# Experts two batches behind the attention, with the high parts of their tiles made by ScalarE

### What is the reference?

```python
xn = _layernorm(x)
# attention, 16 heads; features of q and k: [1, q/2, q (x) q / (4 sqrt 2)]
qk  = jnp.tril(jnp.einsum('bhsd,bhtd->bhst', q, k))
qkv = jnp.einsum('bhst,bhtv->bhsv', qk, v)
denom = jnp.einsum('bhsd,bhsd->bhs', q, jnp.cumsum(k, axis=2))
out = (qkv / (denom[..., None] + EPS)) @ Wo
# experts: 8 of 64 hidden, the best 2 of each token, and a shared one of 128 hidden
scores = sigmoid(xf @ gate_w.T + lb_bias)
topw, topi = jax.lax.top_k(scores, 2); topw = topw / (topw.sum(-1) + 1e-08)
for e in range(8):
    m = topi == e
    wmean = (topw * m).sum() / max(m.sum(), 1)      # over all tokens of all batches
    out += where(m.any(-1), mlp_e(xf) * wmean, 0)
out += shared_mlp(x)
```

### What does the change do?

The experts that stand beside the attention of batch i are those of batch i - 2 (`LAG = 2`), not i - 1. Stage 1 so has no experts, stage 2 those of batch 0, and two stages without attention stand at the end. Transposes and routing are spread over stages 0 and 1, and DVE makes the choices of the experts in stage 1. Each batch has its own place for the attention's sums in DRAM. The high part of every expert tile is made by ACT (`hidden_hi`), between its squares; DVE does the next tile's product before a tile's low part. The masks of the first batch's high and low parts after the fact are gone, and mean weights are multiplied into the down weights as they are split.

```diff
+LAG = 2
...
-        sums_d = scratch("sums", [DV + 1, H, S])
+        sums_d = scratch("sums", [NB, DV + 1, H, S])
...
+            def hidden_hi(b, j):
+                act.wait_ge(hid_ready, b * TILES + j + 1)
+                nc.scalar.activation(hid_hi[:, j, :], sil[:, j % 2, :], ACT.Copy).then_inc(hid_hi_ready, 1)
+
+            def section_of(i, attend, project, k):
+                p, f, n = i - 1, i - LAG, i + 1
...
                 elif k == 1:
                     squares()
+                    hidden_hi(f, 0)
                     if attend:
-                        sums_out_of_psum(f, 3)
+                        sums_out_of_psum(p, 3)
...
                 elif k == 3:
                     if attend:
                         square(i, 2 * k)
+                        hidden_hi(f, 1)
+                        silu(f, 2)
                         square(i, 2 * k + 1)
...
                 elif k == 4:
                     squares()
                     if attend:
+                        hidden_hi(f, 2)
                         sums_out_of_psum(i, 0)
                 elif k == 5:
-                    squares()
+                    if attend:
+                        square(i, 2 * k)
+                        hidden_hi(f, 3)
+                        square(i, 2 * k + 1)
                     silu(f, 4)
...
                 elif k == 6:
-                    squares()
                     if attend:
+                        square(i, 2 * k)
+                        hidden_hi(f, 4)
+                        square(i, 2 * k + 1)
                         sums_out_of_psum(i, 1)
...
+                def hidden(j):
+                    if not by_act:
+                        product(f, j)
+                        parts(f, j, False)
+                    else:
+                        if j == 0:
+                            product(f, 0)
+                        if j < TILES - 1:
+                            product(f, j + 1)
+                        parts(f, j, True)
+
+                hidden(0)
+                hidden(1)
...
+                if first:
+                    route_weights()
+                    route_weight_sums()
+                hidden(2)
+                hidden(3)
+                hidden(4)
...
             iteration(0, True, False, True)
-            iteration(1, True, True, True)
-            with pe.Fori(2, NB - 1) as i:
+            iteration(1, True, False, True)
+            iteration(2, True, True, True)
+            with pe.Fori(3, NB - 1) as i:
                 iteration(i, True, True, True)
             iteration(NB - 1, True, True, False)
             iteration(NB, False, True, False)
+            iteration(NB + 1, False, True, False)
```

More of the change, by code:

```diff
@@ L50 @@
 W_PIECES = 4
[L51 removed]
+W_SLOTS = (9, 11, 13, 15)
+LAG = 2
 SECTIONS = SLOTS // 2
@@ L193, in tile_bank, with choices_bank @@
             return B_P[t][:]
+        def choices_bank(part):
+            return (ps_x[2], ps_x[0])[part]
         def rows_of_group(g):
@@ L246, in iteration @@
             def iteration(i, attend, experts, project):
-                f, n = i - 1, i + 1
-                if attend and experts:
+                p, f, n = i - 1, i - LAG, i + 1
+                one, two = (isinstance(i, int) and i == k for k in (1, 2))
+                if attend:
                     stacks(i, 1)
-                if experts:
[L251 to L267, removed]
@@ L273, in iteration @@
+                if experts:
                     sp.wait_ge(recip_ready, f + 1)
@@ L278, in iteration @@
                     sp.dma_start(rec[:], recip_d.unsqueeze(1).to_broadcast([H, DV, S])).then_inc(rec_in, 16)
-                if attend and experts:
+                    if not isinstance(f, int) or f > 0:
+                        sp.wait_ge(y_ready, f)
+                        sp.sem_inc(turns, 1)
+                    for c in range(PIECES):
+                        sp.dma_start(rows_of_piece(xres, c), piece_of(x, f, c)).then_inc(xres_in, 16)
+                if two:
+                    store_choices(1)
+                if experts and not (isinstance(f, int) and f == NB - 1):
                     sp.wait_ge(hid_masked, f * (TILES - 1) + TILES - 1)
                     sp.sem_inc(turns, 1)
-                    if isinstance(i, int) and i == 1:
-                        sp.wait_ge(lo_masked, TILES - 1)
-                    load_chosen(i)
+                    load_chosen(f + 1)
                 if project:
                     stacks(n, 0)
+                if one:
+                    store_choices(0)
+                    load_chosen(0)
                 if experts:
@@ L523, in beside_first, with choices_out @@
                     last_chunk(15)
-                elif k == 8:
-                    logits_out(1)
+                elif k == 1:
+                    sums_out_of_psum(0, 3)
+                    quad_out(2)
+                elif k == 2:
+                    logits_out(2)
+                elif k == 3:
                     transposed(12)
                     transposed(13)
-                    quad_out(2)
-                    first_sigmoids()
+                    v_out(1)
+                elif k == 4:
+                    sums_out_of_psum(1, 0)
                     transposed(14)
                     transposed(15)
-                elif k == 9:
[L533 to L540, removed]
+                elif k == 5:
+                    qk_hi(2, 0)
+                    qk_hi(2, 1)
+                    quad_out(3)
+                elif k == 6:
+                    logits_out(3)
+                    sums_out_of_psum(1, 1)
+                elif k == 7:
+                    qk_hi(2, 2)
+                    qk_hi(2, 3)
+                elif k == 8:
+                    choices_out(0)
+                elif k == 9:
+                    sums_out_of_psum(1, 2)
+            def choices_out(part):
+                act.wait_ge(selT_ps, part + 1)
+                quads = slice(part * QUADS // HALVES, (part + 1) * QUADS // HALVES)
+                nc.scalar.activation(selT[:, quads].rearrange("p q n -> p (q n)"), choices_bank(part)[:, 0:S // HALVES],
+                                     ACT.Copy).then_inc(selT_ready, 1)
+            def hidden_hi(b, j):
+                act.wait_ge(hid_ready, b * TILES + j + 1)
+                nc.scalar.activation(hid_hi[:, j, :], sil[:, j % 2, :], ACT.Copy).then_inc(hid_hi_ready, 1)
+            def section_of(i, attend, project, k):
+                p, f, n = i - 1, i - LAG, i + 1
                 def squares():
@@ L551, in section_of @@
                     squares()
+                    hidden_hi(f, 0)
                     if attend:
-                        sums_out_of_psum(f, 3)
+                        sums_out_of_psum(p, 3)
                 elif k == 2:
                     squares()
[L556 to L559, removed]
+                    if isinstance(i, int) and i == LAG:
+                        choices_out(1)
                     silu(f, 1)
@@ L596, in iteration @@
             def iteration(i, attend, experts, project):
-                first, final = (isinstance(i, int) and i == k for k in (0, NB))
-                if final:
+                if isinstance(i, int) and i == NB:
                     sums_out_of_psum(i - 1, 3)
                 for k in range(SECTIONS):
-                    if first:
+                    if experts:
+                        section_of(i, attend, project, k)
+                    else:
                         square(i, 2 * k)
                         square(i, 2 * k + 1)
-                        beside_first(k)
-                    else:
-                        section_of(i, attend, experts, project, k)
+                        (beside_first, beside_second)[i](k)
             act.wait_ge(const_step, 1)
@@ L781, in best, with first, second @@
                     step(nc.vector.tensor_tensor(one, r, b3(top), ALU.is_equal), route_step)
[L783 to L788, removed]
-                    r.rearrange("p (b c) e -> p b c e", c=NC), 1.0, None, ALU.mult).then_inc(sel_ready, 1)
+                def first():
+                    if h == 0:
+                        dve.wait_ge(scores_e, 1)
+                    else:
+                        dve.wait_ge(logits_ready, QUADS)
+                    dve.wait_ge(consts, 3)
+                    best(best1, first_one)
+                def second():
+                    step(nc.vector.scalar_tensor_tensor(sc, first_one, -4.0, sc, ALU.mult, ALU.add), route_step)
+                    best(best2, second_one)
+                    step(nc.vector.tensor_tensor(r, first_one, second_one, ALU.add), route_step)
+                    nc.vector.tensor_scalar(
+                        sel[:, h * NB // HALVES:(h + 1) * NB // HALVES].rearrange("p b e c -> p b c e"),
+                        r.rearrange("p (b c) e -> p b c e", c=NC), 1.0, None, ALU.mult).then_inc(sel_ready, 1)
+                return first, second
             def wide(t):
@@ L818, in mean_weights @@
```

(124 more changed lines are left out.)

276 lines of the change are left out of this document (126 added, 150 removed).

### Where does the old version spend its time?

One profiled execution on the slowest core, in us unless ns is written; L12 is line 12 of the kernel. 1 busy time (PEld: TensorE's weight loads), 2 busy tenths in 40 slices (PEclk: granted clock), 3 DMA queues, 4 the chain that ended last, 5 costly groups with the idle time before them and its releaser, 6 DMA issues.

```text
span 615.6 us, 14083 instructions
## 1 busy us (share of the span) xinstructions
PE 576.4 (94%) x4332; PEld 341.4 (55%) x4332; DVE 421.6 (68%) x770; ACT 452.1 (73%) x593; POOL 242.0 (39%) x479
## 2 busy tenths in 40 slices
PE   9768885999999999999999999999999999999983
PEld 4434463565665555565656566555556665656541
DVE  7995879575766757675757576675867576756664
ACT  6688955487878878787878787887878787887820
POOL 1353426144444344434434434434343443433500
PEclk9888979799999999999999999999999999999997
DMA  3960422465656554545556565555454555656241
GB/s 123 335 196 3 142 63 62 127 164 157 156 175 153 152 165 100 193 101 162 142 161 163 160 156 175 146 148 165 99 185 109 155 160 155 157 171 157 73 73 36
DMA packets 119586, 87.29 MB, mean 142 GB/s; under 512 B 77776, under 2 KB 88400, under 8 KB 118992
## 3 DMA queue, kind: packets, MB, share of 16 engines
q1 hardware_dynamic: 119568, 87.07, 51.7%
HBM read 27.14 MB, written 9.57 MB: 60 GB/s over the span
## 4 chain that ended last, share of the span: by engine, by line
PE 78%; DVE 9%; issue 7%; ACT 4%; DMA 1%; SPq 0%; ACTq 0%; POOL 0%; DVEq 0%; POOLq 0%
PE ps_av L1063 23%; PE ps_s L1035 15%; PE ps_x L1079 9%; PE ps_x L1015 9%; PE ps_x L1017 7%; PE ps_x L1016 7%; PE ps_x L1084 3%; PE ps_x L1096 2%; PE ps_av L976 2%; ACT sil L463 1%; ACT wts L446 1%; DMA xnT<-in_x 1%; DVE sil L738 1%; DVE hid_hi L742 1%; PE ps_x L988 1%
## 5 line engine op out<-in xcount | busy, mean ns | idle before, releaser
L446 ACT ACTIVATE wts<-ps_s 128x1024 f32<-128x1024 f32 x320 | 311.9, 1025 | 50.4 <-PE ps_s L1035 48.3
L341 POOL TENSOR_SCALAR_AFFINE_SELECT wts<-wts 128x256 f32<-128x256 f32 x256 | 129.8, 530 | 162.6 <-ACT wts L446 162.6
L1063 PE MATMUL ps_av<-wts,v_padded 128*10 128x512 f32 (+3 forms) x2048 | 151.3, 436 | 0.8 <-ACT raw_sums L453 0.8
L1035 PE MATMUL ps_s<-q_stack,k_stack 64*128 64x512 f32 (+3 forms) x1024 | 123.4, 348 | 4.6 <-ACT wts L446 2.6
L1035 PEld LDWEIGHTS ps_s<-q_stack,k_stack 64*128 64x128 f32 x1024 | 79.3, 187 | 71.2 <-issue 46.7
L337 POOL TENSOR_SCALAR_AFFINE_SELECT wts<-wts 128x256 f32<-128x256 f32 x128 | 54.8, 428 | 139.2 <-ACT wts L446 138.6
L1063 PEld LDWEIGHTS ps_av<-wts,v_padded 128*10 128x10 f32 x2048 | 50.9, 92 | 88.5 <-issue 81.8
L1015 PE MATMUL ps_x<-xa_hi,w_hi 128*128 128x512 f32 x176 | 78.3, 445 | 4.9 <-DVE cum L893 3.3
L453 ACT ACTIVATE raw_sums<-ps_av 128x512 f32<-128x512 f32 x64 | 38.3, 599 | 58.7 <-PE ps_av L1063 57.6
L727 DVE TENSOR_TENSOR sil<-sil,chosen 128x512 f32<-128x512 f32 x60 | 44.6, 743 | 47.3 <-ACT sil L463 47.3
L1017 PE MATMUL ps_x<-xa_lo,w_hi 128*128 128x512 f32 x176 | 70.0, 398 | 0.0
(11 more groups left out here) (155 smaller groups left out, 656.6 us busy)
## 6 DMA issues: line engine op xcount, KB each, us to landing
q_stack<-qk_parts SPq DMA_DIRECT2D x96, 256.0 KB, 2.5
k_stack<-qk_parts SPq DMA_DIRECT2D x96, 256.0 KB, 2.7
chosen<-choices SPq DMA_DIRECT2D x32, 256.0 KB, 4.4
sums<-raw_sums SPq DMA_DIRECT2D x64, 72.0 KB
xres<-in_x SPq DMA_DIRECT2D x64, 64.0 KB, 2.2
num<-sums SPq DMA_DIRECT2D x16, 256.0 KB, 3.4
rec<-recip SPq DMA_DIRECT2D x16, 256.0 KB, 3.5
out<-y SPq DMA_DIRECT2D x64, 64.0 KB, 1.9
```

The costliest lines, as they stand in the source:

```text
L341: nc.gpsimd.affine_select(out=v, in_=v, pattern=[[0, 2], [1, P]], **keep).then_inc(masked, 1)
L446: nc.scalar.activation(wts[:, g % 2, j, :], ps_s[:, u % 2, :], ACT.Square, bias=1.0, scale=0.25).then_inc(squares_ready, 1)
L1035: last = nc.tensor.matmul(ps_s[:, u % 2, a * S + lo:a * S + lo + S - key * P], k_st[rows, 2 * g + k, key * P:(key + 1) * P], q_st[rows, 2 ...
L1063: last = nc.tensor.matmul(ps_av[32 * j:32 * j + VCOLS, key * P:S], vp[:, key, g * GROUP + j, :], w, start=(n == 0), stop=(n == 3))
```

### What were the times without the change?

| | before |
|---|---|
| time, median of 3 | 617.15 us |
| time of the profiled execution | 617.29 us |
| its span | 615.6 us |
| PE busy | 576.4 us (94%) |
| ACT busy | 452.1 us (73%) |
| DVE busy | 421.6 us (68%) |
| POOL busy | 242.0 us (39%) |
| mean granted clock of PE | 0.968 |
| start of the first and of the last transposition of an output tile (`y`) | 118.3 us, 610.1 us |

### Faster or slower?

Change in run time: +4.3%.

The changed kernel took 643.71 us (median of 4, 641.91 to 645.40) against 617.01 us before. The ratio is 1.043, with a 95% interval of 1.040 to 1.046: 26.7 us slower.

What follows compares the result with a forecast made beforehand. The prediction took TensorE (PE) to bound the middle, busy 32.85 of 33 us, so only the ends could move. It summed -23 + 4 + 12 + 1 = -6 to 611 us, 8 times in 10 between 603 and 619.

Steps and rivals of the forecast that it cites:

- a shorter first two stages: Start of the kernel: batch 1's attention no longer shares its stage with batch 0's experts, and fewer transposes; gains about 23 us.
- routing work moved into the first stage with experts: First stage with experts: the routing's weights give DVE some 9 us more beside its 22; costs 4 us.
- the tail: End of the kernel: one added stage of experts without attention, partly offset by a shorter last stage; loses 12 us.
- the loop: Repeated middle stages: ACT gets five copies of 0.5 us, so PE may wait 0.1 us a stage, 1 us in all.
- strongest way to slower: Middle stages: squares late behind the added copies, 0.8 us in each of 14, 11 us, 621 us; slower overall given 0.22.
- The extra stage of experts alone: End of the kernel: five tiles at about 2.2 us, 11 us, with output and start 16 us more.
- the last stage was to be 4 us shorter: Last stage of experts: saves 4 us by shorter tiles and by sums that are long in.
- the steady stages could get no shorter: Fourteen middle stages of 33.25 us: the change takes no work from PE, so they can't get shorter.

### Why was the prediction wrong?

Predicted were 611 us (603 to 619), as -23 for a shorter first two stages, +4 for routing work moved into the first stage with experts, +12 for the tail, +1 for the loop. Measured were 643.7 us. The direction was wrong, and each of these four terms was too hopeful.

**The main cause** of the measured outcome is the new handling of the expert tiles: the high parts copied by ACT, and the next tile's product taken before a tile's low part. With the distance of two batches and none of that handling the kernel took 623.5 us against 616.7 before; with it 643.7 us. So some 20 of the 27 us come from the handling and about 7 us, net, from the distance. (The two profiled executions differ by only 17.3 us up to the last tile: 14.3 in the twelve steady stages, 1.3 in stage 15, 2.5 in the tail and -0.8 in the head. The one with the distance alone was 3.5 us above its median.)

**The loop, forecast +0.1 us a stage, 1 us in all.** This step failed worst: that the copies added to ACT would make PE wait only a little. A steady stage grew from 33.47 to 34.67 us, 15.7 us in all with stage 15. The step saw the full clock and PE's 32.85 of 33 us and took ACT's 7 us of idle time in a stage for room. But ACT works in order, and what counts is when it reaches what PE waits for: its squares, and the last tile's gate activation, which frees the PSUM bank of the next projection. Start of that activation, counted from the stage's output transposition, PE's wait for it in that stage, and the length of a steady stage:

| kernel | last gate activation | PE waits for it | steady stage |
|---|---|---|---|
| distance alone, DVE makes all parts | +20.36 us | 0.15 us | 33.48 us |
| and only the last tile's copy on ACT | +20.36 us | 0.15 us | 33.50 us |
| all copies on ACT, tile 2's a square earlier | +20.88 us | 0.66 us | 34.00 us |
| product ahead, no copies | +21.41 us | none; 0.57 us for squares | 34.59 us |
| all copies on ACT, tile by tile | +21.48 us | 1.04 us | 34.59 us |
| the changed kernel | +21.53 us | 1.02 us | 34.67 us |

Where the copies are on ACT, each 0.1 us of that activation is 0.1 us of the stage: there was no slack for it, as PE already waited 0.15 us for it before. With the product ahead and no copies the stage is as long by another way, through late squares, and the activation is late as a consequence. In the changed kernel both act. ACT sits 1.23 us for DVE's low part, which leaves it 0.67 us late at the first sums out of PSUM (+18.73 instead of +18.06 us), and tile 3's copy behind them adds the 0.50 us more that bring the gate activation to +21.53 us.

The prediction's strongest way to slower was that squares come late behind the added copies, at 0.8 us a stage and 621 us in all. With the copies alone it was not so: PE waited no longer for squares (8.8 us over the span, 8.5 without copies), but 13.9 instead of 1.8 us before products that need a bank freed by a gate activation, and the stage grew by 1.1 us. Late squares came from DVE's new order.

**DVE's new order was not priced at all.** The prediction has no term for taking the next tile's product first. With two buffers of `sil` it has a price: with it, and without any copy on ACT, ACT sat 0.94 and 1.69 us for DVE's low parts, and the kernel took 644.7 us, as much as the whole change. In the changed kernel the same wait is 1.23 us.

**The tail, forecast +12 us, was +18.1 us.** Two terms were mis-sized, if the tail is split as here. The extra stage of experts alone was counted at 16 us and cost 19.3 (24.71 us, of which the 5.4 us of the last sums, 583.90 to 589.29 us, stood there before as well). And the last stage was to be 4 us shorter and was 1.2 us shorter (19.59 us against 26.17 - 5.39 = 20.78). A tile was to take 2.2 us there. The chain that ended last of the changed kernel, for one tile:

```profile
603.13 0.70 DVE sil L786
...
603.86 0.70 DVE sil L797
...
604.58 0.61 ACT hid_hi L581
...
605.24 0.61 ACT sil L475
605.85 0.02 issue
605.87 0.70 DVE sil L786
```

That is 2.74 us from mask to mask (603.13 to 605.87), where the kernel before took 2.51 us (594.15 to 596.66): product, copy on ACT and the gate activation behind that copy stand in a row, and the high part on DVE, at 0.44 us in the kernel before, had been the cheaper place. With DVE making the parts tile by tile the two stages of experts alone were 2.5 us shorter. The other 15.6 us of the tail are the price of the distance itself.

**The head, forecast -23 and +4, was -6.7 us.** Stage 1 ended (its third sums out of PSUM) at 103.50 us instead of 120.63, so 17.1 us earlier. Stage 0 ended 7.4 us earlier (60.41 instead of 67.82 us), more than the 3 us forecast, but stage 1 took 43.1 us where 29 were estimated from ACT's work. The estimate left out the sync engine's order: it stored batch 0's sums behind its wait for the last transposes, and ACT sat 8.80 us for that store. With the store ahead of that wait stage 1 took 32.0 us and ended at 92.55 us, 28 us earlier than before, and the kernel took 633.0 instead of 643.7 us. And stage 2 was 43.9 us long, 10.5 over a steady one of before where 4 were counted (41.1 us with the distance alone). PE waited in it for DVE, which made the routing's weights first, and then ran for a while at a lower clock. Windows of the changed kernel (us, busy us and instructions of PE, PEld, DVE, ACT and POOL, granted clock, DMA share, GB/s):

```profile
123.30:126.40 3.10, 0.05 (x1) 0.00 (x0) 3.03 (x5) 0.03 (x1) 0.87 (x1) 1.00 0.69 97
126.40:134.50 8.10, 7.55 (x44) 3.24 (x44) 3.71 (x6) 5.54 (x8) 1.94 (x5) 0.58 0.46 132
```

PE had stood idle for 3.13 us, waiting for DVE's product of tile 3. Then it was granted 0.58 of full speed for 8.1 us, so mostly the lower level of 1.2 GHz and not 2.4. The stretch from the first projection to the end of the second product with v took 8.06 us there (126.48 to 134.54) and 4.86 us in a steady stage with the distance alone (299.92 to 304.78), of which 0.3 us are a longer wait. So I estimate that of the 10.5 us by which stage 2 was longer, 3.1 us are the wait and 2.9 us the lower clock behind it; 1.2 us are the loop's growth, and the rest was not split.

**What was right:** the steady stages could get no shorter (the 33.25 us given for one is a mean over thirteen of 33.48 and stage 15 of 30.37); the head gains from a stage without experts, which then takes about what ACT's work sets (32.0 us with the store first, 29 forecast); the tail pays. With the signs right, the sizes summed to -6 where the chip gave +27.

The Trainium skill, page "Perfetto Trace Analysis", section "Optimizing Scalar/DVE Operations", says that when DVE is saturated some of its work may be worth moving to ScalarE. Here that condition was not met: DVE was busy 22.42 of 33 us, and moving 80 copies off it bought nothing while they stood in line with the squares. No run here shows a saturated DVE.

A sum that was not run: the distance alone with the store first should come to about 623.5 - 10.7 = 613 us, if the two effects add, a little under the 616.7 us of before. The same wait for the store stood there with the distance alone (8.61 us).

### What carries over to other kernels?

An engine's idle time in a stage is room only if the instruction that the bound engine waits for (here a gate activation that frees a PSUM bank) does not come later. So look at what will stand in the queue between the engine's last idle time and that instruction. The last tile's copy, behind it, cost 0.02 us a stage; the four ahead of it cost 1.1 us, and 0.5 us with one of them a square earlier. Where a product is taken ahead over only two buffers, ask who waits for the buffer; here it cost 1.1 us a stage, and whether a third buffer would mend that was not run. And when a stage is added at the end to shorten one at the start, price it by its serial chain, 19 us here, not by the busy time of one engine.

### What did the runs show of the hardware?

The same 128x512 copy on ACT took 632 ns (median of 80) from SBUF as fp32r, and 598 ns from PSUM as fp32 (median of 64, the sums). The output type is not what differs: the high parts of q and k, from PSUM as fp32r, took 600 ns (median of 60, kernel before). The page "Perfetto Trace Analysis" of the Trainium skill, section "Optimizing Scalar/DVE Operations", gives ScalarE a larger access overhead on SBUF (about 93 ns) than on PSUM (about 51 ns), and says that a profiled duration shows about twice as much. The trace agrees in direction; in size the 32 to 34 ns here are below the 42 ns between the page's two figures, and well below twice that. On DVE, the same high part took 0.43 us (median of 80, kernel before).

Two waits cost PE more than their own length. Behind idle times of PE of 8.2 us and of 3.13 us the mean granted clock was 0.61 from 85.84 to 90.00 us, and 0.58 from 126.40 to 134.50 us, where it was 1.00 before them. Where the first wait was taken away, the clock stayed at 1.00 through stage 1.

With the distance alone the time lay between 622.2 and 627.0 us, the mean granted clock of PE being 0.980 in the shortest and 0.971 in the longest, while the kernel before, on the same chip, stayed within 615.8 to 617.4 us. Why is not shown: with the product ahead and no copies, and nearly the same head, it lay between 644.4 and 645.4 us. The head of the distance alone, run again with the last tile's copy on ACT and on another chip, ended at 142.01 us instead of 145.94. Differences of 2 us in the head between two profiles are therefore not read here.
